# Latent attention: stationary operands of 32 columns in place of zero-padded ones of 128

**Profiler page.** How to read it: one execution, slowest core, us unless ns; L and a number is a source line. 1 busy time by engine, 2 the same in 40 slices (tenths; PEclk the granted TensorE clock), 3 DMA queues, 4 the chain that set the end, 5 groups by cost and what they waited for, 6 DMA issues and landing times.

```text
span 1247.8 us, 17243 instructions
## 1 busy us (share of the span) xinstructions
PE 1187.6 (95%) x6016; PEld 878.0 (70%) x6016; DVE 728.7 (58%) x1352; ACT 603.4 (48%) x1219; POOL 446.5 (36%) x367
## 2 busy tenths in 40 slices
PE   7999999999999997999999999999999888999996
PEld 6966767866755666697777678777865677878772
DVE  5376574366585442346554755565466468777782
ACT  4364463454563343235433533353345268878761
POOL 0054463344466000004332523243246026565650
PEclk9999999999999999999999999999999899999997
DMA  8012112022015627201101120211017269888800
GB/s 281 1 35 76 33 61 68 1 68 68 9 35 176 186 84 255 68 9 51 60 18 59 40 71 1 77 52 42 10 34 278 78 223 328 292 304 293 291 34 9
DMA packets 73424, 129.73 MB, mean 104 GB/s; under 512 B 6632, under 2 KB 17131, under 8 KB 73084
## 3 DMA queue, kind: packets, MB, share of 16 engines
q1 hardware_dynamic: 73340, 128.63, 31.2%
HBM read 128.29 MB, written 0.33 MB: 103 GB/s over the span
## 4 chain that ended last, share of the span: by engine, by line
PE 89%; DVE 5%; ACT 3%; issue 2%; DMA 0%; POOL 0%; SPq 0%; POOLq 0%; DVEq 0%; ACTq 0%
PE banks L756 18%; PE banks L483 13%; PE banks L484 12%; PE banks L485 12%; PE banks L685 4%; PE banks L775 4%; PE banks L1537 4%; PE banks L1597 4%; PE banks L1058 2%; PE banks L1577 2%; PE banks L545 2%; PE banks L1562 1%; PE banks L1563 1%; PE banks L1567 1%; DVE s_conv L1830 1%
## 5 line engine op out<-in xcount | busy, mean ns | idle before, releaser
L995 POOL TENSOR_TENSOR total<-total,scores 128x512 f32<-128x512 f32 x237 | 306.7, 1294 | 266.8 <-ACT scores L847 253.9
L945 DVE TENSOR_TENSOR top<-top,banks 128x512 f32<-128x512 f32 x248 | 170.1, 686 | 232.2 <-ACT scores L842 230.9
L842 ACT ACTIVATE scores<-banks 128x512 f32<-128x512 f32 x264 | 157.1, 595 | 272.3 <-PE banks L485 269.4
L756 PE MATMUL banks<-scores,values 128*128 128x512 f32 x528 | 267.9, 594 | 2.6 <-ACT scores L847 2.6
L847 ACT ACTIVATE scores<-scores 128x512 f32<-128x512 f32 x264 | 165.2, 629 | 60.1 <-DVE scores L961 57.1
L961 DVE TENSOR_TENSOR scores<-scores,banks 128x512 f32<-128x512 f32 x264 | 176.8, 679 | 4.6 <-PE banks L744 4.6
L483 PE MATMUL banks<-q_hi,k_hi 128*128 128x512 f32 x264 | 161.8, 613 | 8.5 <-issue 6.6
L483 PE MATMUL banks<-wv_hi,ctx_hi 128*128 128x256 f32 x392 | 124.0, 316 | 0.0
L756 PEld LDWEIGHTS banks<-scores,values 128*128 128x128 f32 x528 | 98.0, 188 | 36.8 <-ACT scores L847 11.0
L1774 POOL TENSOR_TENSOR gate_lo<-s_w,gate_hi 128x512 fp32r<-128x512 f32 x64 | 93.3, 1489 | 68.0 <-ACT gate_hi L1717 68.0
L485 PE MATMUL banks<-wv_hi,ctx_lo 128*128 128x256 f32 x392 | 110.9, 283 | 0.0
(11 more groups left out here) (266 smaller groups left out, 1957.9 us busy)
## 6 DMA issues: line engine op xcount, KB each, us to landing
s_w<-s_in SPq DMA_DIRECT2D x36, 1024.0 KB, 5.8
ring<-Wq SPq DMA_DIRECT2D x64, 256.0 KB, 4.2
ring<-Wo SPq DMA_DIRECT2D x64, 256.0 KB, 2.8
s_w<-s_out SPq DMA_DIRECT2D x16, 1024.0 KB, 5.5
m_wo<-m_wo SPq DMA_DIRECT2D x32, 256.0 KB, 3.0
s_acum<-acum_rows SPq DMA_DIRECT2D x16, 512.0 KB, 6.1
e_w<-e_w SPq DMA_DIRECT2D x6, 1024.0 KB, 9.5
ring<-Wk SPq DMA_DIRECT2D x12, 256.0 KB, 3.5
```

What stands on the lines that cost most here:

```text
L756: pe.matmul(banks[:, OUT_BANKS[g % 2], :], values[:, tile, kv * P:(kv + 1) * P], scores[:, u % SLOTS, :], start=(tile == 0), stop=(tile == ...
L842: nc.scalar.activation(scores[:, u % SLOTS, :], banks[:, u % SCORE_BANKS, :], ACT.Copy).then_inc(self.sem("s_kept"), 1)
L945: ins = nc.vector.tensor_tensor(top[:], top[:], s, ALU.max)
L995: ins = nc.gpsimd.tensor_tensor(total[:], total[:], s, ALU.add)
```

**Timings so far.**

- median of 3 runs: 1249.29 us (1248.72 to 1253.49)
- the profiled execution: 1249.61 us, span 1247.8 us
- TensorE busy: 1187.6 us (95%)
- VectorE, ScalarE, GpSimd busy: 728.7, 603.4, 446.5 us
- share of the closing chain on TensorE: 89%
- products, as L1058: 64 passes, first at 407.5, last at 462.3 us, median 592 ns each
- latents, as L1114: 64 passes, first at 432.3, last at 478.6 us, median 275 ns each

**Computes.**

```python
# 32 heads, 64 dims without and 64 with rotation, value dim 128, latent rank 32
a     = x @ wq_a.T ; q = rmsnorm(a, q_ln) @ wq_b.T
kv    = x @ wkv_a.T
c     = rmsnorm(kv[:, :32], kv_ln)        # the latents, 128 tokens x 32
k_pe  = rope(kv[:, 32:])
k_nope, v = split(c @ wkv_b.T)            # per head
p     = softmax(causal(q . k * scale))    # per head, 128 x 128
out   = concat(p @ v) @ wo.T              # 4096 -> 512
```

**Patch.** The padded operands and all that GpSimd did for them are gone. Each head's matmul takes its bare 32 columns and writes its own 32 rows of the bank with `start` and `stop` both set; each of the four latent matmuls signals. Products are issued a whole quad at a time: four quads ahead of the loop, one at the end of each of the rounds 0 to 3. ScalarE's copies of the quads move along.

```diff
-    "pool_steps": [("m_cleared", 2), ("m_spread", 6), ("m_cpad_clear", 1), ("m_cpad_ready", 4)],
+    "pool_steps": [("m_cleared", 1), ("m_spread", 2)],
...
-            def products(count):
-                for h in range(done[0], done[0] + count):
-                    q = h // 4
-                    if h % 4 == 0 and q >= 2:
-                        pe.wait_ge(*reach("m_w2_ready", q - 1))
+            def products(q):
+                if q >= 2:
+                    pe.wait_ge(*reach("m_w2_ready", q - 1))
+                for j in range(4):
+                    h = 4 * q + j
                     pe.wait_ge(sem(f"m_wo_in{h % WO_SLOTS}"), 16 * (h // WO_SLOTS + 1))
-                    pe.matmul(banks[:, PRODUCT_BANK[q % 2], :], m_wvpad[:, h, :], m_wo[:, h % WO_SLOTS, :],
-                              start=(h % 4 == 0), stop=(h % 4 == 3)).then_inc(sem("m_wo_used"), 1)
-                done[0] += count
+                    pe.matmul(banks[32 * j:32 * j + 32, PRODUCT_BANK[q % 2], :], m_wvc[:, h, :], m_wo[:, h % WO_SLOTS, :],
+                              start=True, stop=True).then_inc(sem("m_wo_used"), 1)
...
             def latents(n):
                 pe.wait_ge(*reach("m_pT_ready", n + 1))
-                if n == 0:
-                    pe.wait_ge(*reach("m_cpad_ready", 4))
-                else:
+                if n:
                     pe.wait_ge(*reach("m_u_ready", n))
                 for j in range(4):
-                    mm = pe.matmul(banks[:, 0, 0:P], m_cpad[:, j, :], m_pT[:, n % 2, j * P:(j + 1) * P],
-                                   start=(j == 0), stop=(j == 3))
-                mm.then_inc(sem("m_u_full"), 1)
+                    pe.matmul(banks[32 * j:32 * j + 32, 0, 0:P], m_a[:, 192:224], m_pT[:, n % 2, j * P:(j + 1) * P],
+                              start=True, stop=True).then_inc(sem("m_u_full"), 1)
...
             pe.wait_ge(*reach("m_wq_in", 32))
-            pe.wait_ge(*reach("m_spread", 6))
+            pe.wait_ge(*reach("m_spread", 2))
             absorbed(0)
-            products(1)
+            pe.wait_ge(*reach("m_wkv_in", 32))
+            products(0)
...
             absorbed(1)
+            products(2)
             products(3)
             pe.wait_ge(*reach("m_a_ready", 1))
...
-            products(1)
             q_up(0)
-            products(2)
             for n in range(QUADS + 2):
...
-                if n < QUADS - 2:
-                    products(2)
                 if n < QUADS:
                     scores(n)
...
-                if n < QUADS - 2:
-                    products(2)
+                if n < QUADS - 4:
+                    products(n + 4)
...
             absorbed(0)
             ln_act(act, 1)
+            act.wait_ge(*reach("m_wa_in", 96))
+            product(0)
+            product(1)
             act.wait_ge(*reach("m_latent", 1))
...
             absorbed(1)
+            product(2)
+            product(3)
             act.wait_ge(*reach("m_aT_full", 1))
...
-            product(0)
             nope(0)
-            product(1)
...
-                if n < QUADS - 2:
-                    product(n + 2)
+                if n < QUADS - 4:
+                    product(n + 4)
```

More of the change, by code:

```diff
@@ L349, in build @@
         m_aT = place("m_aT", [P, 2, TOK])
-        m_cpad = place("m_cpad", [TOK, 4, P])
+        where[0] += 2048
         m_u = place("m_u", [P, 8, TOK])
-        m_wvpad = place("m_wvpad", [P, NHEAD, P], at=k_base)
         where[0] = scores_base
@@ L1048, in mla_pe @@
         def mla_pe(pe):
-            done = [0]
-            def products(count):
-                for h in range(done[0], done[0] + count):
-                    q = h // 4
-                    if h % 4 == 0 and q >= 2:
-                        pe.wait_ge(*reach("m_w2_ready", q - 1))
+            def products(q):
[3 more added lines that the diff above has]
+                    h = 4 * q + j
                     pe.wait_ge(sem(f"m_wo_in{h % WO_SLOTS}"), 16 * (h // WO_SLOTS + 1))
-                    pe.matmul(banks[:, PRODUCT_BANK[q % 2], :], m_wvpad[:, h, :], m_wo[:, h % WO_SLOTS, :],
-                              start=(h % 4 == 0), stop=(h % 4 == 3)).then_inc(sem("m_wo_used"), 1)
-                done[0] += count
+                    pe.matmul(banks[32 * j:32 * j + 32, PRODUCT_BANK[q % 2], :], m_wvc[:, h, :], m_wo[:, h % WO_SLOTS, :],
+                              start=True, stop=True).then_inc(sem("m_wo_used"), 1)
             def absorbed(half):
@@ L1189, in mla_act @@
             absorbed(1)
+            product(2)
+            product(3)
             act.wait_ge(*reach("m_aT_full", 1))
-            act.wait_ge(*reach("m_wa_in", 96))
             nc.scalar.activation(m_aT[:, 0, :], banks[:, 1, 0:P], ACT.Copy, scale=m_lnw[:, 0:1])
@@ L1195, in mla_act @@
                                  scale=m_lnw[64:96, 1:2]).then_inc(sem("m_aT_ready"), 1)
-            product(0)
             nope(0)
-            product(1)
             for n in range(QUADS + 2):
                 if n >= 2:
-                    act.wait_ge(*reach("m_u_full", n - 1))
+                    act.wait_ge(*reach("m_u_full", 4 * (n - 1)))
                     nc.scalar.activation(m_u[:, n - 2, :], banks[:, 0, 0:P], ACT.Copy).then_inc(sem("m_u_ready"), 1)
@@ L1213, in mla_act @@
                     if n >= 3:
-                        act.wait_ge(*reach("m_u_full", n - 2))
+                        act.wait_ge(*reach("m_u_full", 4 * (n - 2)))
                     nc.scalar.activation(m_pT[:, (n - 1) % 2, :], banks[:, 5, :],
@@ L1287, in mla_pool_weights @@
             nc.gpsimd.memset(flat(m_wkbd[:]), 0.0).then_inc(sem("m_cleared"), 1)
-            nc.gpsimd.memset(flat(m_wvpad[:]), 0.0).then_inc(sem("m_cleared"), 1)
-            pool.wait_ge(*reach("m_cleared", 2))
+            pool.wait_ge(*reach("m_cleared", 1))
             pool.wait_ge(*reach("m_wkv_in", 32))
@@ L1294, in mla_pool_weights @@
             pool.wait_ge(*reach("m_spread", 2))
[L1295 to L1305, removed]
         EXPERT = (ACT.Tanh, ACT.Gelu, ACT.Silu)
@@ L1327, in moe_sync @@
             sp.dma_start(e_b2[:], a["e_b2"]).then_inc(sem("e_b2_in"), 16)
-            sp.wait_ge(*reach("m_u_full", QUADS))
+            sp.wait_ge(*reach("m_u_full", 4 * QUADS))
             second(2)
@@ L2024, in _ @@
             rsqrt_pool(pool, "m_var", 1, ln[:, 14:16], ln[:, 16:18])
-            mla_pool(pool)
             ln_pool(pool, 2)
```

**Estimate beforehand.** The prediction took TensorE to bound the stretch, with ScalarE the next limit. Rounds 9.2 us shorter, less 3.3 us at the front, gave net 6 us less: 1243.5 us, 8 in 10 between 1238 and 1252.

**Outcome.** New time over old: 0.9977, so close to no change.

The changed kernel takes 1248.99 us in the median of 18 runs, before takes 1252.55 us in the same rounds: a ratio of 0.9977, 95% interval 0.9966 to 0.9987, so about 2.9 us faster (0.0023 x 1252.55). One run of before (2441.94 us) and two of the changed kernel (2002.80 and 2002.85 us) were slow runs, which the ratio leaves out. A second set of rounds gave 0.9984 (0.9971 to 0.9997), 2.0 us. The forecast was 6 us.

What follows compares the result with a forecast made beforehand.

Steps and rivals of the forecast that it cites:

- Side by side: Products of a quad on TensorE: one head's second pass overlaps the next's first, 5 steps instead of 8, 2.15 us.
- The round: Round of four heads: TensorE falls by 1.6 us to about 6.0; ScalarE next limits it at about 6.1 to 6.4.
- The stretch of rounds: Rounds from 421.39 to 465.30 us: about 34.7 us after the change instead of 43.9, so 9.2 less.
- The front: Before the transposes at 417.1 us: sixteen heads instead of five push first q_up from 418.49 to about 422, 3.3 us back.
- The case on the other side: Four matmuls run one after another: sixteen heads up front cost 8 us, two shorter rounds return 4.3, kernel about 1253 us.
- The sum around it: Whole kernel: 9.2 us less in the rounds against 3.3 us back at the front, net 6 us less.

**Why the direction was right and the size was not.**

**The outcome.** The kernel became 2.9 us faster (ratio 0.9977, 0.9966 to 0.9987; 0.9984 in a second set), about half of the 6 us forecast. The main cause of the gain is that matmuls that write different 32 rows of a bank run side by side: four heads' products cost TensorE 1.00 us instead of 3.44. With only the columns made bare and the old order kept, the kernel was 5.0 us faster (0.9960). With only the order changed it was 5.9 us slower (1.0047). So the gain comes from the width; the new order is a loss with padded operands and shows no gain with bare ones.

**Side by side.** The forecast had a quad in 5 steps of 0.43 us, 2.15 us, because each fp32 matmul is two passes. Measured: 1.00 us for all eight passes, little more than the 0.86 of one head. The step was right in kind and twice too dear. The Trainium skill, TensorE: Matmul & The Clock Gate, section Part 3, gives 2.38x for three column tiles; here four, in fp32, gave 3.44x (3.44 / 1.00), so the trace agrees that they overlap.

**The round.** Forecast: 6.0 to 6.4 us with a quad and 5.45 without, as ScalarE bounds it. Measured: 5.88 and 5.31. The size held; the bound is not ScalarE alone. In the round from 442.12 us, ScalarE holds the chain for 3.4 us (the transposed probabilities, the exponentials, the copies of a quad, of `u` and of the queries), then TensorE for 2.5 us (scores, projection, transposes), and ScalarE is busy only 3.50 us of 5.88, TensorE 4.89. This chain through both engines is why cheaper quads brought no more. With the bare columns in the old order TensorE itself filled a round of the same length, 5.89 us. The Trainium skill, TensorEngine Tiling (Array Packing), section Performance Considerations, warns that evacuation can become the limit once tiling has sped TensorE up; this trace agrees in part, as copies out of banks are 1.7 of the 3.4 us.

**The stretch of rounds.** From the first queries to the seventh quad's scores the forecast was 34.7 us instead of 43.9. It took 36.5 (425.51 to 462.02 us), so 7.4 us less and not 9.2. The last four of those rounds did better than forecast, 22.4 us (439.62 to 462.02) instead of 23.7. The first two rounds were put too low: from the first queries to the third quad's scores 14.1 us passed instead of 11. The forecast had counted what TensorE saves there. Before needs 15.2 us, with TensorE busy throughout (421.39 to 436.55 us, the row below). In the changed kernel the chain from 427.9 to 439.6 us lies on VectorE and ScalarE instead: rotation, mask and maximum, exponentials and copies, one behind the other. The lower clock (0.57 from 424 to 432 us) is the smaller part of it: with two needless matmuls ahead of this stretch and the clock at 1.00 until 428 us it still took 13.4 us, and so it did with bare columns in the old order at 1.00 throughout.

```profile
436.55 0.89 PE banks L1094 x8
```

**The front.** Forecast 3.3 us later for the first `q_up`; measured 2.0 (11.30 against 9.29 from the normalized tokens on). The wait for the fourth quad's weights is as long: its products took 3.01 us where those of the third took 0.99. The forecast had no term for these loads. The case on the other side, four matmuls one after another, was built by padding the operands in the new order: the front was 8.3 us longer, as forecast, but the rounds gave back only 1.7 us and not 4.3 (first `q_up` to the addition to `x`: 60.29 us against 62.01), and the kernel took 1257.4 us, not 1253.

**The step that failed.** The latent attention took 66.43 and 64.97 us in two traces against 71.30 in both of before: 4.9 and 6.3 us less, where 6 were forecast. That this net came out is partly luck, as the front cost 1.3 us less than forecast and the rounds brought 1.8 us less. The sum around it failed: the forecast put everything outside this stage at nothing, as if a TensorE with less to do kept its full clock and the experts behind it cost what they did. TensorE was busy 7.61 of 7.61 us in a round of before, with the clock at 1.00. Now it waits: it was busy 2.35 us of 4.00 before the clock fell near 425 us, and 2.54 of 4.00 from 474 to 478 and 0.58 of 4.00 from 478 to 482 us, with the clock low again from about 479 to 489 us. The experts' first 32 passes took 6.77 and 6.29 us against 5.29 and 6.02 in before and 3.84 at the full clock, and the experts as a whole 1.1 us more in the mean of two traces each (34.96 against 33.86). In the runs behind the ratios the mean granted clock was 0.977 and 0.976 (medians of 16 and 12 runs of the changed kernel), and 0.983 and 0.982 in before (16 and 23 runs).

**The test of that.** Ten needless matmuls in the waits of the changed kernel made it faster: 0.9939 (0.9919 to 0.9959) of before, some 5 us better than without them. From 440 us to the end of the experts the clock stayed at 1.00, and the experts took 31.81 us. Five of them in before gave 0.9992 (0.9982 to 1.0002). Before had lost its clock behind the latent attention too, so the change did not invent that loss; it made it larger and added the one near 425 us. Between the two kernels with needless matmuls lie 6.6 us, about what was forecast, so the clock can account for what was missing; as the two were run in different sets and each holds added work of its own, that is an estimate from their ratios.

**What stays open.** In sums of latent attention and experts the traces give 4.5 us (105.2 against 100.7 in the mean of two each), the timed runs 2 to 2.9. The rest lies in code that did not change: from the experts to the end 735.7 and 738.2 us against 734.0 and 734.7. Kernels with bare columns otherwise had 734.1 and 735.4 there, so two traces can't say whether that is the change's. A low stretch of the clock at 401 to 407 us, ahead of all changed matmuls, cost one trace of the changed kernel 3.0 us (6.72 us for eight passes instead of 3.68); the kernel with bare columns and the old order had a shorter one (5.38 us), the second trace of the changed kernel and the one with ten needless matmuls had none, nor had any of the four traces with padded operands. TensorE had no idle time ahead of it, so waiting is not what brought this one. Whether GpSimd's missing work or chance is behind it wasn't tried. Nor is it shown when a waiting TensorE loses its clock: in the changed kernel it was busy 7.12 of 10.00 us from 450 to 460 us and kept it, and with bare columns in the old order the clock was at 0.50 from 474 to 478 us, yet the experts took 33.82 us, as in before.

**What to carry to other kernels.**

Stationary operands of 32 columns that write their own 32 rows are worth issuing back to back: two or four of them cost about what one does. Before counting on the saved time, look at what else a round waits for, and at the granted clock: where TensorE turns from the bound into an engine that waits, its clock can fall and the next stage pays, as here. When operands become cheap, keep their place in the old order unless the front has room and their loads have landed; here moving them to the front made it 2 us longer, and the rounds gave back 0.8 to 2.1 us.

**What the runs showed of the hardware.**

- One head of two passes cost 0.86 us padded and 0.97 bare on the chain, two bare heads side by side 0.98, four 1.00. In the quad at 412.5 us four passes started at 412.50 and the other four at 412.96: the two passes of one head follow each other, but the four heads run together, and no staircase is seen. The four latent matmuls of 128 columns went from 1.05 to 0.40 us between the first start and the last end.
- A weight load of 32 columns was recorded with 109 ns against 190 for 128, and all eight of a quad began and ended within 0.16 us.
- Needless work on a waiting TensorE shortened the kernel by some 5 us: 32 passes took 3.84 us at the full clock and 6.77 us with most of them at 0.50.
- The clock also fell once, at 401 us, behind a stretch in which TensorE had been busy 4.00 of 4.00 us.
